# State columns on POOL, text ahead of the images, and block maxima in the preparation of a fused RWKV and quantised FFN block

### What is the reference?

```python
h = patches(x) @ W.T + b + pos_emb                       # 32 x 16 image tokens
h = concat([h, txt], axis=1)                             # 32 x 144 tokens, 256 channels
# attention (RWKV)
y = layernorm(h); ys = y shifted by one token
xm = y * time_mix + ys * (1 - time_mix)
k, v, r = xm @ Wk.T, xm @ Wv.T, xm @ Wr.T
k = exp(min(k, 60)); kv = k * v
S(t) = decay * S(t-1) + y(t)                             # linear recurrence, for y = kv and y = k
wkv = first * kv + S_kv(t-1);  wk = 1e-16 + first * k + S_k(t-1)
h = h + (sigmoid(r) * wkv / wk) @ Wo.T
# FFN: weights in 4 bits by blocks of 32, activations in 16 bits by the maximum of the whole tensor
s = max(|block|) / 7;  w = clip(round(w / s), -8, 7) * s
x = qdq(layernorm(h)); up = qdq(x @ w_up.T); gate = qdq(x @ w_gate.T)
gate = qdq(gate * q16(sigmoid(gate)))
h = h + qdq(gate * up) @ w_down.T
```

### What was edited?

- The state columns of the text units (both inputs and both totals of the scans) are written by one copy on POOL, two units ahead, in place of four copies on VectorE. The four buffers of a unit lie side by side.
- The first text group (units 2 and 3) is normalised, transposed and scaled ahead of the images; its mixing on POOL still comes behind theirs. Mixing runs four units ahead, with four `am` buffers and three of mixed tokens.
- The block maxima of the second and third weight matrices move from the late units to the preparation; the loads are reordered, and the first text batches are split 2, 4, 3, 3, 4.
- POOL rounds weights by writing int16 and copying back, in place of adding and subtracting a large constant. The products of the first matrix come behind the mixing of the images, and the other two matrices wait for the activation scale.
- The last unit's quotient moves to VectorE; the position bias is added last; two groups of 12 warm-up matmuls stand ahead of the last Wo products.

```diff
...
 LN1_LOADS = ((0, 2), (2, 6), (6, NCH))
-LN1_BATCHES = ((0, 2), (2, 6), (6, 12), (12, NCH))
-MAGIC = 1.5 * 2.0 ** 23
-WARM = (8, 12, 6, 7)
+LN1_BATCHES = ((0, 2), (2, 6), (6, 9), (9, 12), (12, NCH))
+WARM = (8, 8, 6, 7, 12)
...
         u = [cut("BIG", CT * 2) for _ in range(2)]
-        am = [cut("BIG", SEGW) for _ in range(2)]
-        xm_all = [cut("BIG", CH * GSEQ * P) for _ in range(2)]
+        am = [cut("BIG", SEGW) for _ in range(4)]
+        xm_all = [cut("BIG", CH * GSEQ * P) for _ in range(3)]
...
         h2 = [cut("WORK", 2 * C) for _ in range(4)]
-        ke = [cut("WORK", SEGW) for _ in range(2)]
-        kv = [cut("WORK", SEGW) for _ in range(2)]
-        Pd = [cut("WORK", SEGW) for _ in range(2)]
-        Pn = [cut("WORK", SEGW) for _ in range(2)]
-        wint = WORK[:, used["WORK"] - 4 * SEGW:used["WORK"] - 4 * SEGW + CH * HID]
+        states = [cut("WORK", 4 * SEGW) for _ in range(2)]
+        ke, kv, Pd, Pn = ([s[:, k * SEGW:(k + 1) * SEGW] for s in states] for k in range(4))
+        wint = cut("WORK", CH * HID // 2).bitcast(I16)
...
         def t_bank(v):
-            return T2_BANK if v == 1 else T_BANK
+            return T2_BANK if v in (1, 3) else T_BANK
+        def turned(v):
+            return (v + CH) % (2 * CH) if v < 2 * CH else v
...
             decay_e decay_n decay_first omt_ready rows ones small borders
-            prep_t prep_hi prep_lo wloc wrow wmax wall wscale wratio wround wint wdeq
+            prep_t prep_hi prep_lo wloc wrow wmax wall wscale wratio wint wdeq seeded
...
             st mv ve rs nm xn t1 am_ready ax_ready am_seed xm_ready k_psum v_psum r_psum
-            exp_k tanh_r u_ready ke_min ke_seed kv_seed kv_ready pd pn seed_d seed_n fk wkv z_ready den num rec rw
+            exp_k tanh_r u_ready ke_min kv_ready pd pn seed_d seed_n fk wkv z_ready den num rec rw
...
-            sp.dma_start(raw_ffn[0], wg).then_inc(S["ffn_in0"], 16)
             load_txt(0)
+            for n, weight in enumerate((wg, wu, wd)):
+                sp.dma_start(raw_ffn[n], weight).then_inc(S[f"ffn_in{n}"], 16)
...
             load_txt(2)
-            sp.dma_start(raw_ffn[1], wu).then_inc(S["ffn_in1"], 16)
-            sp.dma_start(raw_ffn[2], wd).then_inc(S["ffn_in2"], 16)
...
-            def blocks(n):
-                return [t.rearrange("p (k b) -> p k b", b=BLK) for t in (raw_ffn[n], wint)]
...
-                wb, wi = blocks(n)
+                wb = raw_ffn[n].rearrange("p (k b) -> p k b", b=BLK)
                 pool.wait_ge(S["wloc"], n + 1)
+                nc.gpsimd.tensor_tensor(wb, wb, by_block(brec, n), ALU.mult).then_inc(S["wratio"], 1)
+                pool.wait_ge(S["wratio"], n + 1)
...
                     pool.wait_ge(S["wdeq"], n)
-                nc.gpsimd.tensor_tensor(wi, wb, by_block(brec, n), ALU.mult).then_inc(S["wratio"], 1)
-                pool.wait_ge(S["wratio"], n + 1)
-                nc.gpsimd.tensor_scalar(wint, wint, MAGIC, -MAGIC, ALU.add, ALU.add).then_inc(S["wround"], 1)
-                pool.wait_ge(S["wround"], n + 1)
-                nc.gpsimd.tensor_scalar(wint, wint, WMAX, -WMAX - 1.0, ALU.min, ALU.max).then_inc(S["wint"], 1)
+                nc.gpsimd.tensor_scalar(wint, raw_ffn[n], WMAX, -WMAX - 1.0, ALU.min, ALU.max).then_inc(S["wint"], 1)
...
             def weight_products(n):
-                wb, wi = blocks(n)
-                pool.wait_ge(S["wint"], n + 1)
+                wb = raw_ffn[n].rearrange("p (k b) -> p k b", b=BLK)
+                pool.wait_ge(S["wint"], 2 * n + 1)
+                nc.gpsimd.tensor_copy(raw_ffn[n], wint).then_inc(S["wint"], 1)
+                pool.wait_ge(S["wint"], 2 * n + 2)
                 pool.wait_ge(S["wscale"], n + 1)
-                nc.gpsimd.tensor_tensor(wb, wi, by_block(bmax, n), ALU.mult).then_inc(S["wdeq"], 1)
+                nc.gpsimd.tensor_tensor(wb, wb, by_block(bmax, n), ALU.mult).then_inc(S["wdeq"], 1)
+            def seed(v):
+                s = states[v % 2].rearrange("p (t k w) -> p t k w", t=2, k=2)[:, :, :, 0:GSEQ * (NTXT + 1)]
+                s = s.rearrange("p t k (s x) -> p t k s x", x=NTXT + 1)[:, :, :, :, 0]
+                of = seeds[:, 0:2, v % CH, of_group(v)].unsqueeze(1).to_broadcast([P, 2, 2, GSEQ])
+                pool.wait_ge(S["seed_d"], min(v - 1, CH))
+                pool.wait_ge(S["seed_n"], min(v - 1, CH))
+                pool.wait_ge(S["pd"], v - 1)
+                pool.wait_ge(S["pn"], v - 1)
+                nc.gpsimd.tensor_copy(s, of).then_inc(S["seeded"], 1)
...
-                m, a = plain(xm[v // CH % 2][v % CH], v), am[v % 2]
-                pool.wait_ge(S["am_ready"], v + 1)
+                m, a = plain(xm[v // CH % 3][v % CH], v), am[v % 4]
+                pool.wait_ge(S["am_ready"], turned(v) + 1)
...
                 pool.wait_ge(S["am_seed"], v + 1)
-                pool.wait_ge(S["ax_ready"], v + 1)
+                pool.wait_ge(S["ax_ready"], turned(v) + 1)
...
+            rsqrt_txt(0)
             weight_integers(0)
-            rsqrt_txt(0)
             rsqrt(1, 0, PX, ("ve_img", "rs_img"), 1)
+            mix(0)
+            mix(1)
+            rsqrt_txt(1)
             weight_products(0)
-            rsqrt_txt(1)
-            for v in range(-3, NV):
+            clamp(0)
+            mix(2)
+            mix(3)
+            for v in range(NV):
...
                     quotient(v - 1)
-                if v >= 0:
-                    denominator(v)
-                    numerator(v)
-                if 0 <= v + 1 < NV:
+                denominator(v)
+                numerator(v)
+                if v + 2 < NV:
+                    seed(v + 2)
+                if v + 1 < NV:
...
                     rsqrt_out(v - 3)
-                if v + 3 < NV:
-                    mix(v + 3)
-                if v == -1:
-                    rsqrt_txt(2)
-                if v == 3:
-                    rsqrt_txt(3)
-            quotient(NV - 1)
+                if v + 4 < NV:
+                    mix(v + 4)
+                if v in (0, 3, 7):
+                    rsqrt_txt({0: 2, 3: 3, 7: 4}[v])
...
                 rsqrt_out(c)
+            pool.wait_ge(S["x_scale"], 1)
...
                     last = nc.tensor.matmul(PSUM[:, g, 0:C], tok_in[:, f, C + g * P:C + (g + 1) * P], tok_in[:, f, 0:C],
-                                            start=False, stop=(f == KT - 1))
-                    if f == KT - 1:
-                        last.then_inc(S["tok_psum"], 1)
+                                            start=(f == 0), stop=False)
...
                 for g in range(PX):
-                    nc.tensor.matmul(PSUM[:, g, 0:C], sel, pos_bias[0:PX + 1, g, :], start=True, stop=False)
+                    nc.tensor.matmul(PSUM[:, g, 0:C], sel, pos_bias[0:PX + 1, g, :], start=False, stop=True).then_inc(S["tok_psum"], 1)
...
-                pe.wait_ge(S["xn"], SEQS * 2 * (v // CH + 1))
-                if v >= 2:
-                    pe.wait_ge(S["ax_ready"], v if v > 2 else 1)
+                pe.wait_ge(S["xn"], SEQS * 2 * (turned(v) // CH + 1))
+                if turned(v) >= 2:
+                    pe.wait_ge(S["ax_ready"], {0: 1, 1: 2, 4: 3}.get(v, v))
...
-                oh, x = v % CH, xm[v // CH % 2]
+                oh, x = v % CH, xm[v // CH % 3]
...
             warm_up(WARM[0], zeros)
-            tok_pos()
...
                 tok(f)
+            tok_pos()
...
             nc.tensor.transpose(PSUM[0:1, O_BANK, 0:P], wloc[:, 0:1], ident[:]).then_inc(S["wrow"], 1)
+            t1(2)
+            t1(3)
...
             nc.tensor.matmul(PSUM[:, O_BANK, P:P + 1], ones[0:1, :], wmax[:], start=True, stop=True).then_inc(S["wall"], 1)
-            for v in range(-3, NV):
-                if v == -1:
-                    pe.wait_ge(S["wscale"], 1)
-                    warm_up(WARM[1])
-                    pe.wait_ge(S["img_h"], PX)
-                    pe.wait_ge(S["attn_in"], 16)
-                if 0 <= v + 1 < NV:
+            t1(0)
+            t1(1)
+            pe.wait_ge(S["wscale"], 1)
+            warm_up(WARM[1])
+            pe.wait_ge(S["img_h"], PX)
+            pe.wait_ge(S["attn_in"], 16)
+            project_k(0)
+            project_v(0)
+            project_r(0)
+            for v in range(NV):
+                if v + 1 < NV:
                     project_k(v + 1)
-                if v + 3 < NV:
-                    t1(v + 3)
+                if v + 4 < NV:
+                    t1(v + 4)
...
                     wo(v - 2)
-                if 0 <= v + 1 < NV:
+                if v + 1 < NV:
...
                     t2(v - 5)
-                if 0 <= v + 1 < NV:
+                if v + 1 < NV:
                     project_r(v + 1)
+            pe.wait_ge(S["exp_k"], NV)
+            warm_up(WARM[4], ident, K_BANK)
             t2(NV - 5)
+            warm_up(WARM[4], ident, K_BANK)
...
                 if c >= 4:
-                    act.wait_ge(S["t1"], CH * ((c - 4) // 2 + 1))
```

(94 more changed lines are left out.)

### Where does the old version spend its time?

The page is one execution under the profiler, slowest core; times in us unless marked ns, Lnnn a source line. Parts: engine busy times, 40 slices in busy tenths (PEclk is TensorE's granted clock), DMA queues, the critical chain, the costliest instruction groups (busy, mean ns, idle before and its releaser), DMA issues.

```text
span 550.6 us, 7262 instructions
## 1 busy us (share of the span) xinstructions
PE 481.8 (87%) x2324; PEld 287.4 (52%) x2324; DVE 460.4 (84%) x688; ACT 333.4 (61%) x440; POOL 181.9 (33%) x169
## 2 busy tenths in 40 slices
PE   8576897999999797649999989999989897799997
PEld 6453454555655454534444444444434343688886
DVE  2578799999999999578999999999969999646462
ACT  2074565587877535334555489999768977443430
POOL 0867568778787564378300000000000000000000
PEclk8989899899999979758999999999999899799999
DMA  8900000001010000100000000000000001043433
GB/s 334 396 2 0 1 21 32 26 20 39 19 40 21 36 21 20 54 3 1 0 0 0 0 2 0 0 0 0 0 0 1 0 1 38 3 152 116 149 115 114
DMA packets 11872, 24.47 MB, mean 44 GB/s; under 512 B 1221, under 2 KB 5957, under 8 KB 11466
## 3 DMA queue, kind: packets, MB, share of 16 engines
q1 hardware_dynamic: 11552, 24.12, 11.9%
q10 hardware_dynamic: 298, 0.09, 0.1%
HBM read 14.77 MB, written 9.44 MB: 44 GB/s over the span
## 4 chain that ended last, share of the span: by engine, by line
PE 31%; DVE 22%; ACT 5%; issue 3%; POOL 1%; DVEq 0%; ACTq 0%; POOLq 0%
PE PSUM L615 15%; PE PSUM L691 13%; DVE gmax L1292 5%; DVE BIG L1302 5%; DVE gmax L1264 3%; DVE gmax L1259 2%; ACT WORK L960 1%; ACT WORK L964 1%; DVE WORK L1309 1%; PE PSUM L555 1%; ACT WORK L905 1%; PE PSUM L536 1%; DVE gmax L1366 1%; DVE amax L1206 1%; DVE nm L1055 1%
## 5 line engine op out<-in xcount | busy, mean ns | idle before, releaser
L615 PE MATMUL PSUM<-XQ,WT 128*128 (+1 forms) x936 | 206.3, 383 | 8.3 <-ACT WORK L964 4.6
L615 PEld LDWEIGHTS PSUM<-XQ,WT 128*128 128x128 f16 x936 | 91.8, 99 | 122.3 <-issue 8.9
L506 PE MATMUL PSUM<-BIG 128*128 128x512 f32 x216 | 106.0, 625 | 17.3 <-POOL BIG L397 17.3
L506 PEld LDWEIGHTS PSUM<-BIG 128*128 128x128 f32 x216 | 40.8, 199 | 58.9 <-issue 36.3
L691 PE MATMUL PSUM<-WT,XQ 128*128 128x256 f16 x648 | 71.4, 274 | 0.0
L691 PEld LDWEIGHTS PSUM<-WT,XQ 128*128 128x128 f16 x648 | 63.5, 98 | 7.8 <-issue 0.2
L457 POOL PARTITION_ALL_REDUCE tot<-amax x3 | 1.1, 357 | 199.4 <-DVE amax L1212 199.4
L1129 DVE RECIPROCAL BIG<-BIG 128x512 f32<-128x512 f32 x18 | 59.8, 3323 | 0.0
L874 ACT COPY BIG<-PSUM 128x512 f32 (+1 forms) x54 | 31.5, 584 | 34.3 <-PE PSUM L615 34.3
L989 ACT ACTIVATE WORK<-BIG,sc 128x1536 int16 (+1 forms) x17 | 26.7, 1573 | 33.5 <-DVE XQ L1403 33.5
L536 PE MATMUL PSUM<-BIG 128*128 128x256 f32 x144 | 39.8, 401 | 7.8 <-POOL BIG L424 7.8
(11 more groups left out here) (140 smaller groups left out, 775.8 us busy)
## 6 DMA issues: line engine op xcount, KB each, us to landing
h_scratch<-WORK SPq DMA_DIRECT2D x18, 256.0 KB, 2.0
XQ<-h_scratch SPq DMA_DIRECT2D x18, 256.0 KB, 2.6
out<-WORK SPq DMA_DIRECT2D x16, 256.0 KB, 2.2
XQ<-in_txt SPq DMA_DIRECT2D x1, 2560.0 KB, 19.3
BIG<-in_tokx SPq DMA_DIRECT2D x3, 768.0 KB, 6.8
BIG<-in_proj SPq DMA_DIRECT2D x1, 1024.0 KB, 11.9
XQ<-in_txt SPq DMA_DIRECT2D x1, 1024.0 KB, 13.8
BIG<-in_wg SPq DMA_DIRECT2D x1, 768.0 KB, 9.7
```

The lines of the kernel that those rows point to most:

```text
L506: last = nc.tensor.matmul(PSUM[:, bank, :], projT[n][:, ih, oh * P:(oh + 1) * P], x[ih], start=(ih == 0), stop=(ih == CH - 1))
L615: last = nc.tensor.matmul(PSUM[:, m, :], wT[a][:, ih, m * P:(m + 1) * P], xq[:, bass.ds(j, 1), 2 * b:2 * b + 2, ih, :].rearrange("p j r t ...
```

### How long did it take before?

| what | before |
|---|---|
| time, median of three runs | 553.56 us (552.05 to 554.45) |
| the profiled execution's own time | 552.41 us |
| its span | 550.6 us |
| mean granted TensorE clock | 0.944 |
| busy, TensorE / VectorE / ScalarE / POOL | 481.8 / 460.4 / 333.4 / 181.9 us |
| 18 units, first projection to last Wo product | 36.6 to 230.6 us |
| first gate matmul | 248.0 us |

### What did the forecast say?

It took VectorE and TensorE as level in the middle units, VectorE alone as pacing the late ones, and POOL's mixed tokens as holding the first. Terms 9 + 6 + 2 + 5.9 - 3, about 20 us, gave 534 us, range 525 to 545.

### What happened to the run time?

Run time went down by 3.0%.

| what | before | after |
|---|---|---|
| time, median | 554.0 us (552.05 to 555.94, 4 runs) | 536.65 us (534.93 to 539.11, 4 runs) |
| ratio | 1 | 0.9695, 95% interval 0.9654 to 0.9736 |
| the profiled execution's own time | 552.41 us | 539.11 us |
| its span | 550.6 us | 537.3 us |
| mean granted TensorE clock | 0.944 | 0.951 |

The account below looks back on a forecast made before the run.

Parts of the forecast that it names:

- The shorter rounding gives 2 us in the preparation: Preparation: the shorter rounding on POOL should give 2 us there.
- The wait for the activation scale gives back 5.9 us, and its work then costs 3 us at the gate stage's start: Behind the units: POOL's weight work moves behind two tiny VectorE operations, 5.9 us back; meeting the gate stage's first casts costs 3.
- Of 18 us taken off VectorE, 9 count, nearly all in the late units: Units: seed copies and block maxima leave VectorE; 9 of 18 us count, nearly all over 160 to 222 us; rest meets TensorE.
- Mixing four units ahead, and mixing the images before the weight products, gives 6 us in the first units: First units, up to 100 us: they wait for mixed tokens from POOL; mixing earlier should give 6 us.
- The way to the other side: Units and gate stage: POOL's longer chain paces units, its weight work delays the gate stage; 557 us, chance of slower 0.04.

### Why was the prediction right in its sum and wrong in three of its terms?

It forecast 534 us, 20 us less, in a range of 525 to 545 us; 536.65 us was measured, 17.4 us less. The gain has two causes of about equal size.

- Work taken off VectorE in the units. With the state copies back on VectorE alone the kernel took 541.85 us (5.2 us more), with the block maxima back in the late units alone 541.55 us (4.9 us more): 10.1 us together. The prediction had this, with 9 us.
- The shorter rounding on POOL. Adding and subtracting a large constant is one POOL operation of 5.4 us on 128 x 1536 elements, in front of a clip of 1.5 us; in its place clipping into int16 takes 1.5 us and the cast back 1.5 us. With the old rounding put back and POOL's wait for the scale left out the kernel took 546.33 us, with the new one and the wait left out 535.91 us: 10.4 us. Of these, 2.7 us are a collision in the gate stage that the kernel before did not have, so about 7.7 us of the gain is the rounding's, an estimate from these times. The prediction gave it 2 us, in the preparation alone.

1. *The shorter rounding gives 2 us in the preparation.* Mis-sized. In the preparation the rounding holds the images' square root, which stands behind it on POOL: it began 25.65 us into the execution with the old rounding put back, at 22.84 us in the kernel after and at 21.38 us without POOL's wait, so 2.8 to 4.3 us. The rest of its effect lies where the prediction did not look for it: behind the units (2.6 us) and in the gate stage, from the first gate matmul to the first of the up product (79.0 against 75.1 us; 76.3 us in the kernel before), where a VectorE operation that meets the long one on POOL lasts until POOL's ends. One cast took 5.37 us, which takes 0.43 us alone.

2. *The wait for the activation scale gives back 5.9 us, and its work then costs 3 us at the gate stage's start.* The 5.9 us are two tiny VectorE operations behind the units, one for the last norm and one for the maximum, which lasted 2.73 and 3.52 us beside POOL's. They did shrink to 0.16 and 0.17 us, and the 3 us were 2.6 us. But the wait as such gave nothing: without it the kernel took 535.91 us against 536.65 us. It moves the collisions from before the scale (2.9 us) to behind it (2.6 us, and 1.6 us within the gate stage). The step that failed is that both were put down to when POOL starts; the longer of them was due to how long POOL's operation is: with POOL starting as before but rounding in the new way it is 1.12 us. That is with the new rounding; what the wait is worth beside the old one was not run. The Trainium skill, page "SBUF — State Buffer", section "Who interferes with whom", says that POOL and VectorE share a pair of ports as an exclusive lock, that a VectorE operation with two SBUF inputs (against a POOL operation that reads SBUF), or a copy, cast or tensor-scalar in a two-port mode, blocks until POOL's whole instruction is done where POOL's began first, and that `tensor_reduce` on trn2 never does. The trace agrees in the main: the 2-element operations and the casts last to the end of POOL's, while the reductions of the gate stage beside a POOL operation of 3.10 us take 1.74 us, as they do later without one. One operation fits less well: in the kernel before, one of two inputs and 4.31 us ended 0.8 us ahead of POOL's of 5.43 us.

3. *Of 18 us taken off VectorE, 9 count, nearly all in the late units.* Near. The units from 12 to 17 became 6.8 us shorter; with the block maxima back in them they were 6.4 us longer again. The state copies were busy 12.4 us; put back on VectorE they cost 5.2 us, since a unit took 9.05 us against 8.75 us: 0.3 us and not the 0.89 us that they are busy. These 5.2 us lie in all the units, not in the late ones. The reason given, TensorE's pace, was not the one, though TensorE is close behind: VectorE's own chain was as long as the unit in both kernels, and with the copies back on it every unit grew. Two of the four copies stood where VectorE otherwise idles 0.24 us.

4. *Mixing four units ahead, and mixing the images before the weight products, gives 6 us in the first units.* Wrong: from the reciprocal of unit 1 to that of unit 6 it took 48.99 us before and 49.08 us after. The units did not wait for the mixed tokens: VectorE was the limit there too (busy 35.47 us of the 37.2 us up to 100 us before), and the change put three more chunks of text statistics, 1.1 us each, and a wait for their means in unit 8 into the units. With the four batches of before in the new kernel, unit 1 to unit 12 took 98.16 us against 103.23 us, of which 1.9 us went back ahead of unit 1. The order of the images' mixing may have given 1.0 us in the preparation (from their square root to the first projection 10.9 us before and 9.9 us after). Mixing four units ahead was not tried by itself.

5. *The way to the other side*, POOL's in-order chain pacing the units, did not come: POOL's copy took 213 ns, and POOL still idled 33.7 us in all ahead of one of its additions, 28.3 us of it for the scans.

That the sum came out right is in part luck: the rounding's gain stood in place of the wait's and of the early units'. By single edits the parts are 10.4 us (rounding, of which about 7.7 us count), 5.2 us (copies), 4.9 us (maxima), 0 (wait), -2.1 us (statistics moved into the units) and 0 to 2 us for the warm-up matmuls: 16 to 18 us with the 7.7 us, beside 17.4 us. They were measured by taking one part away at a time and need not add up. The last quotient on VectorE and the first text group ahead of the images were not tried by themselves.

### What carries over to other kernels?

Where VectorE and POOL work side by side, ask how long POOL's single operations are and which VectorE operations meet them: shortening a long one helped in three places here, and moving it moved the collision. Since 0.2 us decided which operation met which, and that was worth 2.7 us, read such a gain off more than one run. For an engine that paces a stage, take an operation's worth from start-to-start spacing with and without it, not from its busy time. When statistics or maxima are moved, count where they go: a stretch that VectorE paces can give back more than the preparation wins.

### What did the runs show of the hardware that was not expected?

- On POOL, a tensor-scalar operation on 128 x 1536 float32 took 5.38 to 5.43 us with add and add, and 1.47 us with min and max, 3.7 times less, in every kernel that had both. Min and max into int16 took as little, 1.47 to 1.52 us.
- Two copies of 4 and 2 elements ahead of a scan cost VectorE no time: 3.50 us from the reciprocal to the scan with them, 3.57 us without.
- The granted TensorE clock of the stretch behind the units was 0.65 before, 0.85 after and 0.68 with the warm-up matmuls taken out. The first four Wo products after an idle time of 1.6 us took 2.08 us in that last run and 1.03 us in the kernel after, where warm-up matmuls ran just ahead; that is the step from 1.2 to 2.4 GHz. But of six runs with warm-up matmuls, the last 24 took 2.8 us in three and 3.9 to 4.5 us in three: in these the lower clock was paid in the warm-up matmuls themselves.
- A VectorE operation of one element took 0.16 us where it began 0.01 us ahead of POOL's operation of 2.80 us and 2.63 us where it began 0.19 us behind one of 2.79 us.
